# Two GNN layers on one core: reordered turns in the dense stage, an unchecked scatter and smaller gather groups

### Which function is being tuned?

```python
# x (100000, 64), src and dst (50000,), dst sorted, edge_attr_16 (50000, 16)
h = jnp.maximum(_layernorm(x, axis=-1), 0.0)
x = x + _L0_gnn_ref(h, edge_index, edge_attr_16, ...)
h = jnp.maximum(_layernorm(x, axis=-1), 0.0)
x = x + _L1_gnn_ref(h, edge_index, L1_gnn_W, L1_gnn_b)

def _L0_gnn_ref(x, edge_index, edge_attr, W_l, b_l, W_r, b_r, W_e, att, bias, gamma, beta):
    ...                                   # attention weights alpha per edge and head
    msg = xl[src] * alpha[..., None]
    out = jax.ops.segment_sum(msg, dst, num_segments=n).reshape(n, HEADS * C) + bias
    mean = out.mean(axis=0)
    var = out.var(axis=0)
    out = (out - mean) * jax.lax.rsqrt(var + BN_EPS) * gamma + beta
    return jax.nn.gelu(out + x, approximate=False)

def _L1_gnn_ref(x, edge_index, W, b):
    ...                                   # row and col: the edges and one loop per node
    deg = jax.ops.segment_sum(ones, col, num_segments=N)
    dis = jnp.where(deg > 0, jax.lax.rsqrt(deg), 0.0)
    h = x @ W
    msgs = h[row] * (dis[row] * dis[col])[:, None]
    return jax.ops.segment_sum(msgs, col, num_segments=N) + b
```

### What does the change do?

- Each engine's turn in the dense stage has another order of its parts, v is made and stored a turn later, and x is loaded a turn further ahead. Seven empty turns stand ahead of the last chunk, whose agg is added in PSUM after h and the bias instead of before.
- The layer-norm factors of x are computed for chunks 0 and 1 and then for all the others in one go, in place, instead of 16 columns per turn.
- PSUM for z is opened by matmuls on old data ahead of the batch-norm row, and the first two agg chunks are loaded earlier. ACT loads its Gelu table behind the square root's turn.
- The scatter has no bound: rows that were dropped are now written, each to a spare row of its own behind the nodes.
- Gathers of the last stage are reported in groups of 4 instead of 8; half of its step tables are loaded from ACT's DMA queue.

```diff
--- before.py
+++ after.py
@@ -53,2 +53,3 @@
 EARLY = 2
+BUBBLE = 7
 DVE_ROWS = 5
@@ -74,3 +75,3 @@
 AHEAD = ACC - 1
-MSG_GROUP = 8
+MSG_GROUP = 4
 MSG_GROUPS = ET // MSG_GROUP
...
@@ -199,2 +198,3 @@
         skips = work[:, 3 * ALLT:4 * ALLT]
+        spare_row = work[:, 6 * ALLT:7 * ALLT].bitcast(I32)
         block_in = work[0:1, 4 * ALLT:4 * ALLT + CHUNKS * BLOCKS].rearrange("p (m k) -> p m k", k=BLOCKS)
@@ -267,3 +267,3 @@
                 pool.memset(chunk_first[:, 0:1], N - CHUNK).then_inc(chunks_known, 1)
-                pool.iota(last_node[:, :], pattern=[[0, 1]], base=N - 1, channel_multiplier=0).then_inc(chunks_known, 1)
+                pool.iota(spare_row, pattern=[[1, ALLT]], base=NT, channel_multiplier=ALLT).then_inc(chunks_known, 1)
                 pool.iota(row_n, pattern=[[1, ET]], base=0, channel_multiplier=0).then_inc(chunks_known, 1)
...
@@ -307,6 +306,8 @@
                 dve.reduce_sum(blocks_f[:, :], block_in, AX_X)
-                dve.tensor_scalar(skips, is_end[:, :], -SKIP, SKIP, ALU.mult, ALU.add)
+                dve.tensor_tensor(skips, dst_i[:, :], spare_row, ALU.subtract)
                 dve.drain()
                 dve.tensor_copy(blocks_needed[:, :], blocks_f[:, :])
-                dve.tensor_tensor(row_i[:, :], dst_i[:, :], skips, ALU.add)
+                dve.tensor_tensor(skips, skips, is_end[:, :], ALU.mult)
+                dve.drain()
+                dve.tensor_tensor(row_i[:, :], skips, spare_row, ALU.add)
                 dve.drain()
...
@@ -432,3 +432,3 @@
                         agg, bass.IndirectOffsetOnAxis(ap=row_i[:, a:a + 1].bitcast(U32), axis=0),
-                        rec[:, a, 0:ROW], None, bounds_check=last_row, oob_is_err=False).then_inc(stored[j % 2], 16)
+                        rec[:, a, 0:ROW], None, bounds_check=None).then_inc(stored[j % 2], 16)
                     if j and t == 2:
...
@@ -486,2 +486,13 @@
+        LAST = CHUNKS - 1
+        slots = list(range(LAST)) + [None] * BUBBLE + [LAST]
+
+        def chunk_in(slot):
+            return slots[slot] if 0 <= slot < len(slots) else None
+
+        def each(slot, *stages):
+            if chunk_in(slot) is not None:
+                for stage in stages:
+                    stage(chunk_in(slot))
+
         def hd_of(m):
@@ -522,4 +533,11 @@
                         sp.wait_ge(x1_stored[m % X_RING], 16 * (m // X_RING))
+                        sp.wait_ge(centred, m - X_RING + 1)
                     sp.dma_start(xd_of(m), chunk_at(x, D, m)).then_inc(xd_in[m % X_RING], 16)
+                def load_agg(m):
+                    if m >= 2:
+                        sp.wait_ge(agg_taken, m - 1)
+                    sp.wait_ge(o_blocks, sp.value_load(blocks_needed[0:1, m:m + 1], min_val=1, max_val=BLOCKS))
+                    sp.dma_start(ad[m % 2], chunk_at(agg, ROW, m)).then_inc(ad_in[m % 2], 16)
+
                 for j, v in enumerate((bias, gamma, beta)):
@@ -529,2 +547,4 @@
                     load_x(m)
+                for m in range(EARLY):
+                    load_agg(m)
                 sp.wait_ge(edges_done, 1)
...
@@ -560,12 +574,10 @@
-                load_agg(0)
-                for j in range(CHUNKS + 7):
-                    if j + 1 < CHUNKS:
-                        if j + 1 >= EARLY:
-                            load_x(j + 1)
-                        load_agg(j + 1)
-                    if 0 <= j - 3 < CHUNKS:
-                        store_x1(j - 3)
-                    if 0 <= j - 6 < CHUNKS:
-                        store_v(j - 6)
+                load_x(EARLY)
+                for j in range(len(slots) + 7):
+                    each(j - 3, store_x1)
+                    each(j - 7, store_v)
+                    if EARLY < j + 2 < CHUNKS:
+                        load_x(j + 2)
+                    if j + 1 >= EARLY:
+                        each(j + 1, load_agg)
                 for s in range(X_RING):
@@ -674,3 +686,4 @@
                 def rows(m):
-                    act.wait_ge(x_scaled, m + 1)
+                    if m in (0, EARLY):
+                        act.wait_ge(x_scaled, 1 if m < EARLY else 2)
                     act.wait_ge(xd_in[m % X_RING], 16 * (m // X_RING + 1))
@@ -681,3 +694,4 @@
                         last = act.activation(hd_of(m)[:, at], xd_of(m)[:, at], ACT.Relu,
-                                              bias=nw_of(NW_SHIFT, m)[:, r:r + 1], scale=nw_of(NW_SCALE, m)[:, r:r + 1])
+                                              bias=norm_x[:, 1, m * ROWS + r:m * ROWS + r + 1],
+                                              scale=norm_x[:, 0, m * ROWS + r:m * ROWS + r + 1])
                     last.then_inc(h_made, 1)
@@ -694,5 +708,10 @@
+                def ready_for_gelu(m):
+                    act.activation(pen[:, 1, m:m + 1], eps[:, :], ACT.Gelu)
+
                 def gelu(m):
-                    act.wait_ge(z_made, m + 1)
+                    act.wait_ge(z_made if m < LAST else agg_in_z, m + 1)
                     act.activation(z[m % 2], z[m % 2], ACT.Gelu).then_inc(gelu_made, 1)
+                    if m == LAST:
+                        act.activation(pen[:, 0, 0:1], eps[:, :], ACT.Sqrt)
@@ -710,13 +729,12 @@
-                for j in range(CHUNKS + 5):
-                    if j - 4 in root_after:
-                        root(j - 4)
-                    if 0 <= j - 2 < CHUNKS:
-                        gelu(j - 2)
-                    if 0 <= j - 3 < CHUNKS:
-                        square(j - 3)
+                for j in range(len(slots) + 5):
+                    each(j - 2, gelu)
+                    if chunk_in(j - 4) in root_after:
+                        root(chunk_in(j - 4))
+                    each(j - 3, square)
                     if EARLY <= j < CHUNKS:
                         rows(j)
-                    if 0 <= j - 3 < CHUNKS:
-                        relu_turned(j - 3)
+                    each(j - 3, relu_turned)
+                    if chunk_in(j - 4) in root_after and chunk_in(j - 4) < LAST:
+                        ready_for_gelu(chunk_in(j - 4))
                 act.wait_ge(tabs_stored, 16)
@@ -788,3 +806,7 @@
                 over_groups(pe, group, finish_block, lambda k, last: None, peeled=1)
+                for a in (0, 1, 3):
+                    pe.matmul(ps[:, a * 512:(a + 1) * 512], ones[:, :], w_ea[0:1, 0:512], start=True, stop=True)
                 node_sums(BLOCKS - 1, 0, 2 * TILES)
+                pe.wait_ge(edges_done, 1)
+                pe.matmul(ps[:, 2 * 512:3 * 512], ones[:, :], w_ea[0:1, 0:512], start=True, stop=True).then_inc(z_open, 1)
@@ -794,6 +816,2 @@
                 pe.wait_ge(vecs_copied, 1)
-                for a in range(0, 2048, 512):
-                    last = pe.matmul(ps[:, a:a + 512], ones[:, :], b_rows, start=True, stop=True)
-                last.then_inc(z_open, 1)
-
                 def turn(m):
@@ -807,5 +825,8 @@
                 def z_sum(m):
-                    pe.wait_ge(agg_in_z, m + 1)
+                    if m < LAST:
+                        pe.wait_ge(agg_in_z, m + 1)
+                    else:
+                        pe.wait_ge(x1_made, m - 1)
                     for a in (0, 512):
-                        pe.matmul(z[m % 2][:, a:a + 512], ones[:, :], b_rows, start=False, stop=True, skip_group_check=True)
+                        pe.matmul(z[m % 2][:, a:a + 512], ones[:, :], b_rows, start=m == LAST, stop=True, skip_group_check=True)
                     pe.wait_ge(h_made, m + 1)
@@ -825,9 +846,6 @@
-                for j in range(CHUNKS + 5):
-                    if 0 <= j - 3 < CHUNKS:
-                        turn(j - 3)
-                    if 0 <= j - 1 < CHUNKS:
-                        z_sum(j - 1)
-                    if 0 <= j - 4 < CHUNKS:
-                        weigh(j - 4)
+                for j in range(len(slots) + 5):
+                    each(j - 3, turn)
+                    each(j - 5, weigh)
+                    each(j - 1, z_sum)
...
@@ -1052,11 +1070,11 @@
-                def scale_shift(m):
-                    scale, at = nw_of(NW_SCALE, m), slice(m * ROWS, (m + 1) * ROWS)
-                    if m >= S_RING:
-                        dve.wait_ge(h_made, m - S_RING + 1)
-                    dve.reciprocal(scale, norm_x[:, 0, at])
+                def factors(a, b):
+                    at = slice(a * ROWS, b * ROWS)
+                    dve.reciprocal(norm_x[:, 0, at], norm_x[:, 0, at])
                     dve.drain()
-                    dve.scalar_tensor_tensor(out=nw_of(NW_SHIFT, m), in0=norm_x[:, 1, at], scalar=-0.5,
-                                             in1=scale, op0=ALU.mult, op1=ALU.mult)
+                    scale, shift = (t3(norm_x[:, i, at], ROWS)[:, :, DVE_ROWS:ROWS] for i in range(2))
+                    dve.scalar_tensor_tensor(out=shift, in0=shift, scalar=-0.5, in1=scale, op0=ALU.mult, op1=ALU.mult)
                     dve.drain().then_inc(x_scaled, 1)
+
+                def dve_rows(m):
```

(95 more changed lines are left out.)

### What did one profiled run look like?

One profiled execution on the slowest core, in us unless ns is written; L12 is line 12 of the kernel. 1 busy time (PEld: TensorE's weight loads), 2 busy tenths in 40 slices (PEclk: granted clock), 3 DMA queues, 4 the chain that ended last, 5 costly groups with the idle time before them and its releaser, 6 DMA issues. The chain is left out here.

```text
span 2173.8 us, 32985 instructions
## 1 busy us (share of the span) xinstructions
PE 1370.2 (63%) x7045; PEld 1081.4 (50%) x7047; DVE 1550.4 (71%) x4551; ACT 1066.2 (49%) x2756; POOL 1568.7 (72%) x1593
## 2 busy tenths in 40 slices
PE   1331624526163442616288888888659999999998
PEld 0220523315152331405144555455449999999998
DVE  5447667586776858676759999999666766776776
ACT  1341635435163543626258888888614544443331
POOL 5777777777777777777777777777737777777740
PEclk9775866758586775858578888888775555555555
DMA  6531423224132322312157787777558888887740
GB/s 95 93 98 26 121 66 101 83 58 127 26 113 73 108 78 67 90 36 59 34 159 230 235 250 238 231 238 234 179 133 188 195 188 189 192 189 176 155 109 20
DMA packets 445804, 287.00 MB, mean 132 GB/s; under 512 B 363297, under 2 KB 394383, under 8 KB 445681
## 3 DMA queue, kind: packets, MB, share of 16 engines
q1 hardware_dynamic: 388455, 237.18, 39.5%
q0 software_dynamic: 50496, 48.42, 9.8%
q10 hardware_dynamic: 6730, 0.21, 0.8%
HBM read 172.85 MB, written 116.72 MB: 133 GB/s over the span
## 5 line engine op out<-in xcount | busy, mean ns | idle before, releaser
L590 POOL DMA_INDIRECT work<-in_x,idx_stage x784 | 770.0, 982 | 249.8 <-issue 235.2
L1362 PE MATMUL ps<-rec,work 128*128 x2368 | 520.8, 422 | 31.4 <-issue 19.9
L1362 PEld LDWEIGHTS ps<-rec,work 128*128 128x128 f32 x2368 | 510.3, 332 | 42.1 <-issue 41.2
L431 POOL DMA_INDIRECT agg<-rec,row_i x392 | 416.0, 1061 | 122.2 <-issue 118.5
L1289 POOL DMA_INDIRECT rec<-vt,edge_tab x392 | 370.6, 946 | 120.9 <-issue 115.7
L743 PE MATMUL ps<-ident,work 128*128 128x128 f32 x392 | 81.3, 370 | 424.5 <-ACT work L631 424.2
L631 ACT ACTIVATE work<-work,small 128x64 f32<-128x64 f32 x784 | 265.8, 426 | 115.8 <-DVE small L859 115.8
L743 PEld LDWEIGHTS ps<-ident,work 128*128 128x128 f32 x392 | 62.4, 190 | 436.1 <-ACT work L631 436.1
L1312 ACT ACTIVATE ps<-ps,rec 128x64 f32<-128x64 f32 x784 | 168.9, 303 | 124.0 <-PE ps L1362 122.2
L1393 DVE TENSOR_TENSOR work<-ps,norm_x 128x1024 f32<-128x1024 f32 x152 | 185.6, 1221 | 37.2 <-PE ps L1362 28.6
L1404 DVE TENSOR_TENSOR work<-ps,work x152 | 105.1, 691 | 124.0 <-ACT ps L1312 107.4
(11 more groups left out here) (221 smaller groups left out, 2147.3 us busy)
## 6 DMA issues: line engine op xcount, KB each, us to landing
work<-in_x SPq DMA_DIRECT2D x98, 512.0 KB, 4.0
agg<-work SPq DMA_DIRECT2D x49, 520.0 KB
work<-agg SPq DMA_DIRECT2D x49, 520.0 KB, 4.3
x1t<-work SPq DMA_DIRECT2D x49, 512.0 KB, 5.2
vt<-work SPq DMA_DIRECT2D x49, 512.0 KB
work<-vt SPq DMA_DIRECT2D x98, 256.0 KB
work<-x1t SPq DMA_DIRECT2D x98, 256.0 KB
out_x<-work SPq DMA_DIRECT2D x97, 256.0 KB, 2.9
```

What stands on the lines that cost most here:

```text
L431: pool.indirect_dma_start(agg, bass.IndirectOffsetOnAxis(ap=row_i[:, a:a + 1].bitcast(U32), axis=0), rec[:, a, 0:ROW], None, bounds_check= ...
L590: pool.indirect_dma_start(xg[s][:, a:a + D], None, x, bass.IndirectOffsetOnAxis(ap=idx_stage[s][:, i:i + 1].bitcast(U32), axis=0), bounds_ ...
L1362: last = pe.matmul(acc[:, bass.ds(to[k], D)], onehot[:, r * OH + k * P:r * OH + (k + 1) * P], msgs[:, bass.ds(of[k], D)], start=False, sto ...
```

### How long did it take before?

| | |
|---|---|
| median of 3 runs | 2175.01 us (2171.09 to 2175.54) |
| profiled execution, its time and its span | 2175.59 us, 2173.8 us |
| busy over the span: PE, DVE, ACT, POOL | 1370.2, 1550.4, 1066.2, 1568.7 us |
| 1108 to 1552 us (444 us): PE, DVE, ACT, POOL | 371.07, 399.55, 364.61, 343.18 us, granted clock 0.84, 229 GB/s |
| 1552 to 1606 us (54 us): PE, DVE, ACT, POOL | 28.96, 28.15, 18.19, 17.27 us, granted clock 0.74, 151 GB/s |
| 1606 to 2174 us (568 us): PE, DVE, ACT, POOL | 525.92, 392.92, 226.69, 370.38 us, granted clock 0.51, 159 GB/s |

### What did the forecast say?

DVE was taken to bound the dense stage, with PE not far behind; 37 us from its end plus 4 us from the final stage took 41 us off 2175, 2134 us, shaded to 2137 us, range 2120 to 2158 us.

### Faster or slower?

The edit hardly moved the run time (-0.21%).

The changed kernel takes 2168.43 us (median of 20 runs, 2160.18 to 2177.0) against 2173.94 us (20 runs) before: ratio 0.9979, interval 0.997 to 0.9987. That is 5.5 us faster, where 37 us were forecast. The profiled execution of the changed kernel took 2173.46 us, span 2171.6 us.

What follows compares the result with a forecast made beforehand.

Steps and rivals of the forecast that it cites:

- the end of the dense stage: Dense stage's tail: the last v leaves near 1564 us instead of 1601.40 us, 37 us earlier.
- Start of the dense stage: DVE's first product, waiting until 1107.82 us for a PE filling that now comes early, gives back about 6 us.
- Turns 0.5 us shorter: Dense stage on DVE: reciprocal and its partner leave every turn, 0.5 us per turn, 23 us in 46 turns.
- strongest rival: Dense stage: rearranged turns make PE or SyncE's waits the limit, 10.6 us per turn, costing 46 us, 2182 us; slower 0.04.
- Last agg load with the scatter's end: Dense stage's end: earlier chunks drain during empty turns, so about 17 us of latency remain of 40.
- Scatter 15 us shorter without its bound: Scatter in the dense stage: 0.04 us less per instruction without the check, 15 us in 392.
- Last stage, forecast 4 us: Final stage: step tables on two queues and smaller groups start its matmuls about 4 us earlier.

### Why was the prediction wrong?

The forecast was 2137 us, 37 us less than before; the kernel takes 2168.4 us, 5.5 us less. The direction held, the size did not. Nearly all of the forecast gain (37 us) was to come from the end of the dense stage, and that stage ends only 1.6 us earlier in the profiled executions (the last stage's first load at 1603.38 instead of 1605.04 us). The measured gain is for the most part that of the last stage: with its edits alone (gathers reported in groups of 4, half of the step tables loaded from ScalarE's queue) the kernel before took 2169.6 us against 2174.0, a ratio of 0.9976 (0.9964 to 0.9988), and the whole change gives 0.9979 (0.997 to 0.9987).

The term that failed is the time at which the last chunk's aggregate is loaded. It was to be loaded when the scatter is done, and the scatter was to be done 15 us earlier, which gives 1561.7 - 15 = 1546.7 us. It was loaded at 1580.8 us, 34 us later than that. 15 us are the scatter, which got no shorter. 19 us are the chunks before it, whose results were not ready: the changed order on DVE kept the turns long. Two more microseconds are the last chunk's own latency. The steps one by one:

- **Start of the dense stage, forecast 6 us earlier: right, but lost at once.** The first product comes at 1100.70 instead of 1107.82 us. By the product of chunk 3 this lead has become a lag (1134.61 against 1131.16 us), by the loop of the next point.
- **Turns 0.5 us shorter, 23 us in all: wrong, and it is the main cause.** The forecast did not add these 23 us; it needed them for the chunks ahead of the last to be through in time. It was argued that DVE, busy 399.6 of 444 us, sets the turn, and that work taken from DVE shortens it. That is so in the old order: with the layer-norm factors made in bulk as the only edit, a turn of the kernel before fell from 9.48 to 8.97 us. But the change also put x1 of one chunk ahead of the agg product of the next in DVE's turn. This closes a loop across engines, shown here by a turn of the changed kernel:

```profile
1531.07 1.23 DVE L1142 TENSOR_TENSOR ps<-work,bn_b 128x1024 f32<-128x1024 f32 x1
...
1532.35 2.50 PE L831 MATMUL ps<-w_ea,ones 1*128 1x512 f32 x4 [1.76 <-DVE ps L1142]
...
1534.79 3.78 PE L834 MATMUL ps<-work,ident 128*128 128x512 f32 x4
...
1538.61 1.01 ACT L714 ACTIVATE ps<-ps 128x1024 f32<-128x1024 f32 x1 [3.55 <-PE ps L834]
...
1539.64 1.23 DVE L1171 TENSOR_TENSOR work<-ps,work 128x1024 f32<-128x1024 f32 x1 [1.46 <-ACT ps L714]
...
1541.15 1.23 DVE L1142 TENSOR_TENSOR ps<-work,bn_b 128x1024 f32<-128x1024 f32 x1
```

  Product, matmuls, gelu, x1, next product: 10.08 us here, where the matmuls run at the lower clock for part of the time (3.78 us for a group of four that takes 1.98 us at the higher). Where all of them run at the higher clock the same round takes about 7.8 us, an estimate from 1.23 + 2 × 1.98 + 1.01 + 1.23 us and the steps between. The shortest of the later turns take about 8.5 us, and in them DVE doesn't wait in front of x1; so at the higher clock the loop costs nothing. It costs time where the matmuls are slow: in the first three turns, at the lower clock throughout, a turn takes 11.3 us and DVE waits 12.7 us in front of x1. In the 44 turns behind them it waits another 21 us there, 18 of them in the 25 turns where gelu waits for the matmuls. In the other 19 turns gelu comes right behind a table load of ScalarE (1.28 us), and DVE waits 3 us in all. With only the product put ahead of x1 again, at the same granted clock (0.86 in either kernel behind the first three turns), a turn was 8.84 us up to chunk 45 and 9.09 us up to chunk 47, instead of 9.57; the first three turns took 22.3 us together instead of 33.9, and the kernel took 2158.3 us. The prediction named the rearranged turns as its strongest rival, but looked for them in TensorE's load and in SyncE's wait for a store, not in DVE's own order.
- **Last agg load with the scatter's end, the chunks before it drained: wrong as a result of the turns.** The last chunk's latency was sized well (17 us forecast, 19.0 us measured from 1580.81 to 1599.78 us). But SyncE issues that load behind the store of chunk 47's v. Chunk 47's product comes at 1550.71 us, its v 28 us later at 1578.81 us, and only then the load, 20 us after the end of the scatter's last instruction; in the kernel before it follows that end by 1.2 us. With three empty turns instead of seven the load came at 1564.04 us, yet the last v only 4.6 us earlier: the chunk then waits for DVE and TensorE to finish the drain.
- **Scatter 15 us shorter without its bound: wrong.** 392 instructions take 538.1 us with their gaps, and took 538.2. Their median went from 982 to 969 ns, 5 us in all; waits and delays took it back. The 1.37 us per instruction against 1.25 us of a gather were for the most part not the bound's price. About 26 us of the 538 before are held time: a scatter instruction that begins under a DVE operation with two SBUF tensors is held until that operation is nearly through. The Trainium skill has this in "SBUF — State Buffer", section "SBUF: two separate sides": DVE and GpSimd share a pair of ports, and whichever starts first of a GpSimd operation and a DVE operation in a two-port mode, or with two SBUF inputs where the GpSimd operation reads SBUF, has the pair for the whole instruction while the other blocks. The traces agree where DVE starts first with two SBUF inputs: 43 of 43 such starts under the product were long in one kernel (mean 1.82 us), none of 45 with one input (0.98 us). They show no such block where GpSimd starts first: in the kernel before 43 of 44 products began under a scatter instruction, and they took 1.23 us in the mean (1.42 us at most), as the one that did not.
- **The scatter as the next limit: missed.** Its length was taken as independent of the turns. With the product first in DVE's turn its last instruction came at 1572.0 instead of 1559.4 us. With the bulk factors alone in the old order it came at 1593.0 us, which made that kernel 33 us slower (2207 us); with the batch-norm scale left out, so that the product reads one SBUF tensor, that kernel took 2169.8 us. These are one run each.
- **GpSimd's work behind the scatter: a wait that the forecast left out.** After the scatter GpSimd issues ten more gathers, waits for them and drains for 8.9 us, before the last stage can start. In the kernel before it was through at 1587.0 us and hidden by the last chunk. With the scatter as long as it was, the last stage could not have started before about 1587 us, 18 us earlier than it did, and with a scatter 15 us shorter not before about 1572 us, 33 us earlier; the forecast asked for 37 us. With the product first in DVE's turn, and the scatter ending at 1573.0 us, it was GpSimd that ended the stage, at 1600.2 us.
- **Last stage, forecast 4 us: right,** 4.4 us with its edits alone.

Two things stay open. In the profiled executions the last stage took 560.8 to 568.2 us with its edits and 564.8 to 568.8 us without, and the difference between executions lies mostly in TensorE's idle time between its matmuls (22.6 to 31.4 us), for which the traces name no common cause. So a few microseconds in single profiles say little, and only the medians size that stage. And the kernel with the product first is 15.6 us faster than the kernel before, while its dense stage ends 4.6 us earlier and the edits of the last stage are worth 4.4 us; where the rest comes from is not shown.

### What carries over to other kernels?

When a software pipeline's turns are reordered, follow one chunk's result around the engines and back to where the same engine starts the next chunk: if the consumer of chunk m stands ahead of the producer for chunk m+1 on that engine, the whole round trip is the shortest turn, and work taken off outside that round trip does not shorten it. Add the round trip up at the lower clock too; here it was harmless at the higher one (about 7.8 us) and cost 11.3 us a turn at the lower. Before counting on empty turns to hide a late input, see in which queue its load stands and when the stores ahead of it become ready, and see for each engine when it is through with the stage: the one that was hidden sets the end next. When GpSimd issues DMAs beside DVE, DVE operations with two SBUF tensor inputs lengthen them, and how many are hit can change when only DVE's turn gets shorter.

### What did the runs show of the hardware?

- A held scatter instruction ends about 0.84 us after DVE's operation with two SBUF inputs (1309.54 + 1.88 us against 1309.35 + 1.23 us), so the wait is at its start. One that begins in the last 0.14 us of such an operation has nothing to wait for and keeps its 0.98 us. What begins under a PSUM and SBUF add, a reduction or a product with PSUM input keeps 0.97 to 0.98 us.
- Less work on DVE can hold the scatter more. In the kernel before 42 of 305 scatter instructions between 1120 and 1540 us began under the product, 19 of them in its last 0.14 us, so that 23 were held. With turns of 8.97 us 43 of 279 began under it, and all were held. The sum held went from 25.6 to 54.7 us. A likely reason, not tested, is that two turns (17.9 us) are close to 14 scatter instructions with their gaps (14 × 1.28 us), so that the product meets the same place in GpSimd's series again and again.
- GpSimd's drain at the end of the dense stage takes 8.9 us in each of the eight traces, after its last gathers have landed.
